# Rotations of queries and keys read from the projection's PSUM bank, and the weights' low parts on VectorE

### What does this kernel compute?

```python
def attn_layer(x, Wqkv, qs, ksc, Wo):
    q, k, v = heads of (x @ Wqkv)
    q = l2norm(q) * qs
    k = l2norm(k) * ksc
    q = q * cos * scale + rotate_half(q) * sin * scale
    k = k * cos / scale + rotate_half(k) * sin / scale
    sim = q @ k.T * 8, masked to the window
    return softmax(sim) @ v @ Wo

def ffn_layer(x, g, bln, W1, b1, W2, b2):
    xn = layernorm(x) * g + bln
    a, gate = split(xn @ W1 + b1)
    return a * gelu(gate) @ W2 + b2

for i in range(6):
    x = attn_layer(shift_tokens(x), ...) + x
    x = ffn_layer(shift_tokens(x), ...) + x
```

### What was edited?

ScalarE no longer copies a query or key unit into `with_cos`; it only squares it. VectorE sums the squares, then multiplies the bank by the cosine table into `with_cos` and, with the halves exchanged, by the sine table into `with_sin`. The bank is therefore free for TensorE only when VectorE has read it twice, which the added wait on `parts_ready` says. The subtraction for the low parts of the weights moves from GpSimd to VectorE. The semaphore of the loads of `v_mid` becomes one for each group of heads. The orders of all four engines are new; a load of the table of Exp is written as an item of its own, and the item that loaded the table of Gelu is gone.

```diff
--- before.py
+++ after.py
@@ -64,37 +64,36 @@
 
 
 PE_ORDER = [
-    ("scores", 0), ("mix", 3), ("unit", 1, 0), ("unit", 1, 1), ("project_out", 0), ("unit", 1, 2), ("project_out", 1),
-    ("turned", 0, 0), ("unit", 1, 3), ("turned", 0, 1),
-    ("scores", 1), ("mix", 0), ("turn", 1, 1), ("unit", 1, 5), ("turn", 1, 0), ("unit", 1, 4), ("turned", 1, 0), ("turn", 1, 2),
-    ("turn", 1, 3), ("turned", 1, 1), ("input",), ("norm_turn",),
-    ("scores", 2), ("mix", 1), ("unit", 0, 0), ("gate", 0), ("unit", 0, 1), ("gate", 1), ("unit", 0, 2), ("gate", 2),
-    ("unit", 0, 3), ("value", 0), ("unit", 0, 5), ("turned", 2, 0), ("value", 1), ("turned", 2, 1),
-    ("scores", 3), ("mix", 2), ("down", 0), ("turn", 0, 1), ("value", 2), ("turn", 0, 0), ("down", 1), ("turned", 3, 0),
-    ("unit", 0, 4), ("turn", 0, 2), ("turned", 3, 1), ("turn", 0, 3), ("down", 2),
+    ("scores", 0), ("mix", 3), ("unit", 1, 0), ("unit", 1, 1), ("project_out", 0), ("unit", 1, 2), ("unit", 1, 3),
+    ("turned", 0, 0), ("project_out", 1), ("turned", 0, 1), ("turn", 1, 0), ("turn", 1, 1),
+    ("scores", 1), ("mix", 0), ("turn", 1, 2), ("unit", 1, 4), ("unit", 1, 5), ("turn", 1, 3), ("turned", 1, 0), ("norm_turn",),
+    ("input",), ("turned", 1, 1),
+    ("scores", 2), ("mix", 1), ("unit", 0, 0), ("unit", 0, 1), ("gate", 0), ("turned", 2, 0), ("unit", 0, 2), ("gate", 1),
+    ("unit", 0, 3), ("turned", 2, 1), ("gate", 2),
+    ("scores", 3), ("mix", 2), ("value", 0), ("turn", 0, 0), ("unit", 0, 4), ("value", 1), ("down", 0), ("turn", 0, 1),
+    ("turn", 0, 2), ("value", 2), ("down", 1), ("turned", 3, 0), ("unit", 0, 5), ("turn", 0, 3), ("turned", 3, 1), ("down", 2),
 ]
 ACT_ORDER = [
-    ("out", 3), ("unit", 1, 0), ("unit", 1, 1), ("exp", 0, 0), ("exp", 0, 1), ("unit", 1, 2), ("copied", 0, 0),
-    ("split_high", 0, 0), ("unit", 1, 3), ("copied", 0, 1), ("exp", 1, 0), ("turn", 1, 1), ("split_high", 0, 1), ("out", 0),
-    ("unit", 1, 5), ("turn", 1, 0), ("exp", 1, 1), ("unit", 1, 4), ("copied", 1, 0), ("turn", 1, 2), ("turn", 1, 3),
-    ("copied", 1, 1), ("input",), ("norm_turn",), ("exp", 2, 0), ("gelu_table",), ("gate", 0), ("unit", 0, 0), ("unit", 0, 1),
-    ("gate", 1), ("out", 1), ("unit", 0, 2), ("gate", 2), ("exp", 2, 1), ("unit", 0, 3), ("copied", 2, 0), ("value", 0),
-    ("copied", 2, 1), ("exp", 3, 0), ("unit", 0, 5), ("value", 1), ("turn", 0, 1), ("exp", 3, 1), ("turn", 0, 0), ("value", 2),
-    ("copied", 3, 0), ("unit", 0, 4), ("out", 2), ("turn", 0, 2), ("turn", 0, 3), ("copied", 3, 1), ("split_high", 1, 0),
-    ("split_high", 1, 1),
+    ("out", 3), ("unit", 1, 0), ("unit", 1, 1), ("exp", 0, 0), ("exp", 0, 1), ("unit", 1, 2), ("unit", 1, 3), ("copied", 0, 0),
+    ("copied", 0, 1), ("split_high", 0, 0), ("turn", 1, 0), ("turn", 1, 1), ("split_high", 0, 1), ("exp", 1, 0), ("turn", 1, 2),
+    ("out", 0), ("unit", 1, 4), ("exp", 1, 1), ("unit", 1, 5), ("turn", 1, 3), ("copied", 1, 0), ("input",), ("copied", 1, 1),
+    ("norm_turn",), ("exp", 2, 0), ("unit", 0, 0), ("exp", 2, 1), ("unit", 0, 1), ("gate", 0), ("copied", 2, 0), ("out", 1),
+    ("unit", 0, 2), ("gate", 1), ("unit", 0, 3), ("copied", 2, 1), ("gate", 2), ("exp_table",), ("exp", 3, 0), ("value", 0),
+    ("split_high", 1, 0), ("turn", 0, 0), ("split_high", 1, 1), ("unit", 0, 4), ("out", 2), ("value", 1), ("exp", 3, 1),
+    ("turn", 0, 1), ("turn", 0, 2), ("value", 2), ("copied", 3, 0), ("unit", 0, 5), ("turn", 0, 3), ("copied", 3, 1),
 ]
 DVE_ORDER = [
-    ("mask", 0, 0), ("out", 3), ("mask", 0, 1), ("rotate", 1, 0), ("rotate", 1, 1), ("scale", 0, 0), ("scale", 0, 1),
-    ("add_out",), ("rotate", 1, 2), ("mask", 1, 0), ("rotate", 1, 3), ("scale", 1, 0), ("mask", 1, 1), ("norm_stats",),
-    ("out", 0), ("scale", 1, 1), ("norm_apply",), ("input",), ("mask", 2, 0), ("norm_turn",), ("scale", 2, 0), ("mask", 2, 1),
-    ("rotate", 0, 0), ("rotate", 0, 1), ("out", 1), ("rotate", 0, 2), ("value", 0), ("scale", 2, 1), ("value", 1), ("low", 0),
-    ("mask", 3, 0), ("mask", 3, 1), ("rotate", 0, 3), ("low", 1), ("scale", 3, 0), ("value", 2), ("scale", 3, 1), ("low", 2),
-    ("out", 2), ("residual",),
+    ("mask", 0, 0), ("mask", 0, 1), ("out", 3), ("rotate", 1, 0), ("rotate", 1, 1), ("scale", 0, 0), ("scale", 0, 1),
+    ("rotate", 1, 2), ("rotate", 1, 3), ("add_out",), ("mask", 1, 0), ("norm_stats",), ("mask", 1, 1), ("scale", 1, 0),
+    ("norm_apply",), ("scale", 1, 1), ("split_low", 0, 0), ("out", 0), ("input",), ("mask", 2, 0), ("mask", 2, 1),
+    ("norm_turn",), ("scale", 2, 0), ("rotate", 0, 0), ("split_low", 0, 1), ("rotate", 0, 1), ("scale", 2, 1), ("out", 1),
+    ("rotate", 0, 2), ("rotate", 0, 3), ("mask", 3, 0), ("value", 0), ("low", 0), ("value", 1), ("mask", 3, 1), ("low", 1),
+    ("scale", 3, 0), ("value", 2), ("scale", 3, 1), ("low", 2), ("out", 2), ("split_low", 1, 0), ("split_low", 1, 1),
+    ("residual",),
 ]
 POOL_ORDER = [
-    ("rotate", 1, 0), ("rotate", 1, 1), ("rotate", 1, 2), ("rotate", 1, 3), ("norm_stats",), ("norm_turn",),
-    ("split_low", 0, 0), ("split_low", 0, 1), ("rotate", 0, 0), ("rotate", 0, 1), ("rotate", 0, 2), ("rotate", 0, 3),
-    ("split_low", 1, 0), ("split_low", 1, 1),
+    ("rotate", 1, 0), ("rotate", 1, 1), ("rotate", 1, 2), ("rotate", 1, 3), ("norm_stats",), ("rotate", 0, 0), ("rotate", 0, 1),
+    ("norm_turn",), ("rotate", 0, 2), ("rotate", 0, 3),
 ]
 SHIFT_WIDE = 112
 
@@ -106,6 +105,9 @@
 UNITS_DONE = [max(UNIT_AT[g].values()) for g in range(GROUPS)]
 TURNS_DONE = [max(TRANSPOSE_AT[g].values()) for g in range(GROUPS)]
 VALUES_DONE = [max(UNIT_AT[g][4], UNIT_AT[g][5]) for g in range(GROUPS)]
+
+
+ROTATED_AT = {2 + 10 * g + UNIT_AT[g][u]: (g, u) for g in range(GROUPS) for u in range(4)}
 
 
 def wait(eng, semaphore, value):
@@ -283,10 +285,10 @@
         raw, high = self.chunk_views(h, piece)
         act.copy(high.bitcast(FP32R), raw).then_inc(self.chunk_high, 1)
 
-    def chunk_split_low(self, pool, layer, chunk, h, piece):
-        pool.wait_ge(self.chunk_high, self.chunk_at(layer, chunk, h) * CHUNK_PIECES + piece + 1)
+    def chunk_split_low(self, dve, layer, chunk, h, piece):
+        dve.wait_ge(self.chunk_high, self.chunk_at(layer, chunk, h) * CHUNK_PIECES + piece + 1)
         raw, high = self.chunk_views(h, piece)
-        pool.tensor_tensor(raw.bitcast(FP32R), raw, high, ALU.subtract).then_inc(self.chunk_low, 1)
+        dve.tensor_tensor(raw.bitcast(FP32R), raw, high, ALU.subtract).then_inc(self.chunk_low, 1)
 
     def store_chunk(self, sp, layer, chunk, h):
         raw, high = self.chunk_views(h)
@@ -689,11 +691,10 @@
 
         w_fetched = W.fetched
         params_loaded, scales_loaded, tables_built = sem("params_loaded"), sem("scales_loaded"), sem("tables_built")
-        cleared, mid_loaded = sem("cleared"), sem("mid_loaded")
+        cleared, mid_loaded = sem("cleared"), [sem(f"mid_loaded{g}") for g in range(GROUPS)]
         y_loaded, res_loaded, y_stored = sem("y_loaded"), sem("res_loaded"), sem("y_stored")
         filled, act_read, dve_read = sem("filled"), sem("act_read"), sem("dve_read")
         squares_summed, floored, parts_ready = sem("squares_summed"), sem("floored"), sem("parts_ready")
-        sin_made = sem("sin_made")
         rotated, pool_step, tables_loaded, row_cleared = sem("rotated"), sem("pool_step"), sem("tables_loaded"), sem("row_cleared")
         scores_ready, scores_masked, exp_done = sem("scores_ready"), sem("scores_masked"), sem("exp_done")
         sums_inverted, probs_scaled = sem("sums_inverted"), sem("probs_scaled")
@@ -751,8 +752,8 @@
             def load_mid(m, g):
                 sp.wait_ge(act_read, values_filled(m, g))
                 cols = slice(g * GROUP, (g + 1) * GROUP)
-                sp.dma_start(v_mid[0:WINDOW, cols], v[WINDOW:P, 0, cols]).then_inc(mid_loaded, 16)
-                sp.dma_start(v_mid[WINDOW:P, cols], v[0:WINDOW, 1, cols]).then_inc(mid_loaded, 16)
+                sp.dma_start(v_mid[0:WINDOW, cols], v[WINDOW:P, 0, cols]).then_inc(mid_loaded[g], 16)
+                sp.dma_start(v_mid[WINDOW:P, cols], v[0:WINDOW, 1, cols]).then_inc(mid_loaded[g], 16)
 
             def load_params(layer):
 
@@ -849,6 +850,9 @@
                 wait(pe, act_read, step * FILLS + y)
                 if y <= DVE_READS:
                     wait(pe, dve_read, step * DVE_READS + y)
+                elif y in ROTATED_AT:
+                    g, u = ROTATED_AT[y]
+                    pe.wait_ge(parts_ready, rotation(step, g, u))
 
             def dense(s, item):
                 n, kind = s.n, item[0]
@@ -989,7 +993,7 @@
                 if t % GROUP_HEADS == 0:
 
                     pe.wait_ge(act_read, values_filled(n, t // GROUP_HEADS))
-                    pe.wait_ge(mid_loaded, n * 64 + 32 * (t // GROUP_HEADS) + 32)
+                    pe.wait_ge(mid_loaded[t // GROUP_HEADS], n * 32 + 32)
                 pe.wait_ge(probsT_copied, H + QUAD_HEADS)
                 wait(pe, out_split, Q)
```

(19 more changed lines are left out.)

### What did one profiled run look like?

One profiled execution on the slowest core, in us unless ns is written; L12 is line 12 of the kernel. 1 busy time (PEld: TensorE's weight loads), 2 busy tenths in 40 slices (PEclk: granted clock), 3 DMA queues, 4 the chain that ended last, 5 costly groups with the idle time before them and its releaser, 6 DMA issues. The chain is left out here.

```text
span 3042.4 us, 81409 instructions
## 1 busy us (share of the span) xinstructions
PE 2809.6 (92%) x26408; PEld 2475.6 (81%) x26408; DVE 2401.1 (79%) x7761; ACT 2171.6 (71%) x6102; POOL 1741.5 (57%) x1556
## 2 busy tenths in 40 slices
PE   7679999999999999999999999999999999999996
PEld 5558888888888888888888888888888888888885
DVE  3568888888888888888888888888888888888883
ACT  3357777777777778777777877777777777777772
POOL 3355665655666555666656566565656665555550
PEclk9879999999999999999999999999999999999997
DMA  3202221333321134132233213233221332310110
GB/s 125 89 21 82 77 68 64 125 101 108 101 75 68 64 134 139 61 101 75 68 133 126 79 61 103 73 128 116 85 76 61 103 119 69 97 28 25 36 25 19
DMA packets 140064, 251.68 MB, mean 83 GB/s; under 512 B 14718, under 2 KB 78728, under 8 KB 138632
## 3 DMA queue, kind: packets, MB, share of 16 engines
q1 hardware_dynamic: 139912, 249.76, 25.0%
HBM read 137.72 MB, written 80.55 MB: 72 GB/s over the span
## 5 line engine op out<-in xcount | busy, mean ns | idle before, releaser
L880 PE MATMUL project<-w_qkv,xT 128*128 128x512 f32 x3456 | 917.4, 404 | 10.6 <-ACT v L1054 8.4
L880 PEld LDWEIGHTS project<-w_qkv,xT 128*128 128x128 f32 x3456 | 614.8, 189 | 131.5 <-ACT v L1054 15.1
L1101 ACT ACTIVATE probs<-probs,shift 128x128 f32<-128x128 f32 x1536 | 598.1, 393 | 126.4 <-DVE shift L1319 123.9
L1153 POOL TENSOR_SCALAR sums_sq<-sums_sq 128x8 f32<-128x8 f32 x384 | 222.0, 578 | 707.3 <-DVE sums_sq L1246 699.3
L1319 DVE CUSTOM_DVE_ANT_0 probs<-score,mask,query_scale 128x128 f32<-128x128 f32 x1536 | 442.8, 347 | 151.2 <-PE score L972 149.1
L935 PE MATMUL wide<-nT,w_up 128*128 128x256 f32 x3456 | 477.0, 288 | 85.6 <-DVE gates L1289 76.1
L935 PEld LDWEIGHTS wide<-nT,w_up 128*128 128x128 f32 x3456 | 451.4, 193 | 115.7 <-DVE gates L1289 87.6
L1331 DVE TENSOR_SCALAR probs<-probs,sums 128x128 f32<-128x128 f32 x1536 | 477.5, 373 | 13.8 <-DVE sums L1327 0.2
L1159 POOL TENSOR_TENSOR query_scale<-sums_sq,half 128x8 f32<-128x8 f32 x192 | 374.6, 1951 | 22.1 <-POOL sums_sq L1153 12.1
L1162 POOL TENSOR_TENSOR sums_sq<-sums_sq,half 128x8 f32<-128x8 f32 x192 | 372.4, 1939 | 16.0
L1108 ACT COPY probsT<-turned 128x512 f32<-128x512 f32 x384 | 225.1, 586 | 215.2 <-issue 128.6
(11 more groups left out here) (120 smaller groups left out, 4908.5 us busy)
## 6 DMA issues: line engine op xcount, KB each, us to landing
w_parts_scratch<-staging SPq DMA_DIRECT2D x120, 519.0 KB, 2.7
staging<-in_w_next SPq DMA_DIRECT2D x60, 519.0 KB, 4.9
w_qkv<-w_parts_scratch SPq DMA_DIRECT2D x20, 1536.0 KB, 9.3
v_mid<-v SPq DMA_DIRECT2D x192, 128.0 KB, 2.3
w_up<-w_parts_scratch SPq DMA_DIRECT2D x20, 682.0 KB, 6.3
y_in<-y_scratch SPq DMA_DIRECT2D x48, 256.0 KB, 3.0
res<-y_scratch SPq DMA_DIRECT2D x48, 256.0 KB, 2.7
y_scratch<-res SPq DMA_DIRECT2D x40, 256.0 KB, 3.2
```

What stands on the lines that cost most here:

```text
L880: last = pe.matmul(project[(x - 1) % 2][:], xT[a][:, h, t * P:(t + 1) * P], w_qkv[w][:, h, c, g, :], start=(h == 0 and (a, w) == PASSES[0] ...
L1101: last = act.activation(probs[:, k, cols], probs[:, k, cols], ACT.Exp, bias=shift[:, k, i:i + 1], scale=-1.0, accum_out=sums[:, k, i:i + 1])
```

### How fast was the old version?

| what | value |
|---|---|
| median of 3 runs | 3038.22 us (3037.7 to 3038.64) |
| the profiled execution's own time | 3044.19 us |
| its span | 3042.4 us |
| granted TensorE clock, mean | 0.976 of full |
| TensorE (PE) busy | 2809.6 us, 92% |
| VectorE (DVE) busy | 2401.1 us, 79% |
| ScalarE (ACT) busy | 2171.6 us, 71% |
| GpSimd (POOL) busy | 1741.5 us, 57% |

### What happened to the run time?

New time over old: 0.972, so faster.

The changed kernel takes 2954.0 us (median of 4 runs, 2952.05 to 2958.48) against 3038.16 us before (also of 4 runs). The ratio is 0.972, with a 95% interval from 0.9707 to 0.9734: 84 us less, where 22 us were forecast.

What follows compares the result with a forecast made beforehand. The prediction took TensorE to bound the kernel in the layers. It summed 3038 - 76 (wait for the gates) + 50 (new waits) = 3012 us, said 3016 us, and gave a range of 2965 to 3085 us.

Steps and rivals of the forecast that it cites:

- TensorE bounds the kernel, and the change can only touch its idle time, 3 us a slot: In the layers: TensorE is busy 435.36 of 459 us, none of its work is removed, about 3 us idle a slot.
- Most of the 76 us that TensorE waits for the gates will go: Value products waiting once a slot for VectorE's gates, 76.1 us in all: new orders were to remove most of it.
- VectorE takes over 120 subtractions, 83 us, and this is a cost: Slots that split weights: 692 ns per subtraction, 2.8 us a slot, VectorE going from 83% to about 86%.
- The copies on ScalarE bring little by themselves: 384 copies at 585 ns, about 225 us of ScalarE's time, go; little gain by itself since ScalarE seldom holds TensorE.
- The cosine product gains at most 0.12 us: VectorE's cosine product, 817 ns, no longer in place: at most 0.12 us less each, or 1 us a slot.
- 50 us are given back in new waits: TensorE's new waits for banks, which VectorE now holds longer, and for scaled probabilities: 50 us lost.
- VectorE becomes the pacer, and the kernel takes 3106 us: Second quad's masks to last rotation: two 1.5 us TensorE waits a slot, 144 us over 48 slots; any slowdown had chance 0.38.

### Why was the prediction right about the direction and wrong about the size?

The main cause is that the weights' subtraction left GpSimd. With this alone, in the old orders, the kernel took 2981.65 us instead of 3039.89 us, 58 of the 84 us; put back on GpSimd in the changed kernel it cost 99 us (3053.16 against 2954.0 us). While GpSimd subtracted, from SBUF to SBUF, VectorE's scaling of probabilities, also from SBUF to SBUF, was held up: four scalings took 3.96 us instead of 0.88 us, once in each slot that splits weights. TensorE then waited 2.2 us for the gates instead of 0.4 us, and in half of these slots its clock fell afterwards, for 1.6 us more. Slots that split weights took 59.6 us, the others 57.0 us; afterwards both take about 56.7 us, but for those around the switches of layer (57.6 us). The rest, 28 us from 2981.65 to 2954.0 us, comes from rotations that read the bank and new orders together; neither does it without the other. With VectorE's subtraction in place, the bank reading in the old orders made 3090.65 us of 2981.65, and the new orders with ScalarE's copy 3038.87 us.

By points of the prediction:

- *TensorE bounds the kernel, and the change can only touch its idle time, 3 us a slot.* It does bound it: its waits are what went. But its busy time moved as well, since 56.95 of 60.43 us were busy in a slot with the lower clock against 55.37 of 58.83 us in its neighbour. The mean granted clock rose from 0.976 to 0.987, and TensorE's busy time fell from 2809.6 to 2779.4 us. This term, 30 of the 92 us between the two profiled executions, was missing from the sum.
- *Most of the 76 us that TensorE waits for the gates will go, because the value products stand further apart.* It went (76.1 us became 1.9 us), and the new orders and the bank reading do take it away: it was 1.9 us also in the changed kernel with the subtraction put back on GpSimd. But there this brought no time. TensorE waited 105.0 us for the scaled probabilities instead, against 40.3 us with the subtraction on VectorE. New places in the lists moved the loss; what made it was the hold-up of VectorE, and with the subtraction moved and all places kept the wait for the gates fell by itself to 39.4 us.
- *VectorE takes over 120 subtractions, 83 us, and this is a cost.* This is the step that failed. The subtractions themselves were well sized, 120 times 688 ns. But a transfer between two engines was priced on the engine that receives it, and nothing was entered for what the other one had done to it. GpSimd's 1201 ns were taken as free. With the subtraction alone moved, VectorE was busy for 2396.5 us instead of 2401.1 us: the hold-ups that went outweighed the 83 us that came, and the kernel took 58 us less where this step had it lose. The trace of before held the sign: the scaling of probabilities had a mean of 373 ns, a median of 282 ns and a longest of 3382 ns, and what the prediction read as eight slots of 57.4 us were slots of 56.8 to 60.4 us, the long ones those that split weights.
- *The copies on ScalarE bring little by themselves.* In the new orders they matter: with the copy made but not used the changed kernel took 3006.32 us, 52 us more. In this order of work ScalarE's gates come just in time, and 585 ns for each unit make them late. In the old orders this was not run.
- *The cosine product gains at most 0.12 us.* It gained 0.14 us (817 to 679 ns), but more came with it. A whole rotation went from 2.04 to 1.79 us even in undisturbed places, 0.25 us for each of eight in a slot, since two neighbouring instructions of VectorE start 0.60 us apart without a wait between them and 0.72 us with one.
- *50 us are given back in new waits.* The waits for a bank rose from 8.4 to 23.6 us, those for scaled probabilities from 22.8 to 40.3, those for the layer norm from 22.1 to 27.7: 38 us. But TensorE's other idle time fell by 26 us, which the sum did not have: the 15.5 us in front of the products with the values are no longer in the list, and the 11.0 us of waiting for GpSimd's rotated units are down to 0.5. So TensorE's idle time fell by 62 us, where 76 - 50 = 26 us were forecast.
- *On the other side, VectorE becomes the pacer, and the kernel takes 3106 us.* With the new orders it did not happen. With the same code in the old orders it did: 3090.65 us, with 201.5 us of waiting for banks.

That the direction came right is partly luck, and it had a chance of 0.50 only. The gain was to come from the new orders, against a loss from the subtraction. The new orders and the bank reading without the move of the subtraction made the kernel slower (3053.16 against 3039.89 us); the part that was counted as a loss made it faster.

On the hold-up the Trainium skill, in "SBUF — State Buffer", section "Who interferes with whom", says that VectorE and GpSimd share a pair of ports, that VectorE contends for it in its two-port modes, or with two inputs in SBUF against a GpSimd instruction that reads there, and that in the two-port modes whoever comes first keeps it for the whole instruction. The traces agree on who is held up: the scalings (median 282 ns, longest 3382 ns) and the products of copy and table (up to 1702 ns) were; the products from the bank, with one input in SBUF, never took more than 687 ns in the kernel after, though 47 of the sine products stood beside GpSimd's product from SBUF and 40 beside its addition of the bias. No product from the bank met one of GpSimd's subtractions, with the subtraction put back on GpSimd either. The hold-up could last longer than one instruction of GpSimd: in all 30 slots one scaling, which began during GpSimd's addition, waited through the two subtractions behind it too, for 3.34 to 3.38 us.

On the clock the Trainium skill, in "TensorE: Matmul & The Clock Gate", section "What's actually happening", says that it is set by how busy TensorE has been recently. The trace agrees in that it fell behind idle time in these slots; it also shows that the same 2.2 us of idle time lowered it in one slot (0.60 and 0.55) and not in the next (1.00).

What stays open: the new orders with neither code change were not run, and the semaphore for each group of heads and the place of the table load were not taken apart; no wait for `v_mid` is among TensorE's before or after. The start is 9.6 us shorter; in the kernels that read the bank the first layer norm step came at 247.5 to 250.7 us, in those with the copy in use at 255.7 to 259.5 us, so it goes with that part, but what of it is clock (0.97 against 0.86 from 183 to 244 us) was not taken apart.

### What carries over to other kernels?

Where GpSimd works from SBUF to SBUF, compare mean, median and longest duration of VectorE's instructions in the same stretch before calling GpSimd's work free; a mean well above the median is the sign. Moving the work in time may only choose another victim: two of the four subtractions moved to an earlier moment on GpSimd left the kernel at 3047.47 us, with the wait moved from the gates (76.1 to 21.5 us) to the layer norm (22.1 to 80.6 us). Compare stages with and without the work in question in the one trace that there is: 57.0 against 59.6 us a slot, 78 us over 30 slots, pointed here to what the subtraction cost. And take code and order of work together: the same code made the kernel 84 us faster with the new orders and about 50 us slower with the old ones.

### What did the runs show of the hardware?

GpSimd is held up as well. Its small instructions on 128 by 8 elements, in the kernel before and after (minimum, median, maximum ns):

```profile
L1153 POOL TENSOR_SCALAR sums_sq<-sums_sq x384: 242/630/646, 163.6 to 2953.4; 128x8 f32<-128x8 f32 x192
```

```profile
L1158 POOL TENSOR_SCALAR sums_sq<-sums_sq x384: 237/240/246, 163.5 to 2860.0; 128x8 f32<-128x8 f32 x192
```

They followed VectorE's sum of squares at once, and so met its product from SBUF; with the product from the bank the median fell from 630 to 240 ns. Other kernels bear this out: where the product reads SBUF it was 628 ns (the subtraction alone moved) and 562 ns (the copy back in use), and in the three other kernels where it reads the bank 240 to 241 ns.

A wait between two neighbouring instructions of VectorE has a price. In one rotation of the kernel before, where each step waits for the one ahead, they start 0.71 and 0.72 us apart:

```profile
1273.31 0.68 DVE L1246 TENSOR_REDUCE sums_sq<-with_sin 128x8 f32<-128x512 f32 x1
1274.02 0.69 DVE L1249 TENSOR_TENSOR with_sin<-with_cos,tables 128x512 f32<-128x512 f32 x1
1274.74 0.69 DVE L1251 TENSOR_TENSOR with_cos<-with_cos,tables 128x512 f32<-128x512 f32 x1
1275.35 0.68 DVE L1246 TENSOR_REDUCE sums_sq<-with_sin 128x8 f32<-128x512 f32 x1
```

The last row is the next rotation's sum, which does not wait for the product in front of it: 0.61 us apart, with the product still reading SBUF. So it is the wait and not the bank.

In the kernel after, where the cosine product waits for nothing and stands between the sum and the product that waits for the sum, they start 0.60 and 0.59 us apart:

```profile
2649.41 0.68 DVE L1249 TENSOR_REDUCE sums_sq<-with_sin 128x8 f32<-128x512 f32 x1
2650.01 0.68 DVE L1252 TENSOR_TENSOR with_cos<-project,tables 128x512 f32<-128x512 f32 x1
2650.60 0.68 DVE L1254 TENSOR_TENSOR with_sin<-project,tables 128x512 f32<-128x512 f32 x1
```
